# Behind attention: weight transposes split in two, residual sums, roundings and evictions shared among engines

**Trace summary.** The page is one execution under the profiler, slowest core; times in us unless marked ns, Lnnn a source line. Parts: engine busy times, 40 slices in busy tenths (PEclk is TensorE's granted clock), DMA queues, the critical chain, the costliest instruction groups (busy, mean ns, idle before and its releaser), DMA issues.

```text
span 432.0 us, 8308 instructions
## 1 busy us (share of the span) xinstructions
PE 324.4 (75%) x3209; PEld 268.8 (62%) x3209; DVE 296.0 (69%) x566; ACT 237.9 (55%) x366; POOL 121.3 (28%) x189
## 2 busy tenths in 40 slices
PE   7889747778879999987722999999998000059997
PEld 7577546356768888877402888877886000048886
DVE  5689987784775566653996533348999999953331
ACT  1466655965656766676266133339985399033330
POOL 7413520872853796842102520000000000000000
PEclk9999968998999999996955899999999555559999
DMA  9990242181345444100000000000000000001111
GB/s 182 371 392 23 74 170 75 37 171 36 75 102 107 93 105 90 35 4 2 0 1 0 2 0 0 0 0 0 0 0 2 0 0 0 1 0 49 61 49 49
DMA packets 21477, 25.43 MB, mean 59 GB/s; under 512 B 9105, under 2 KB 18322, under 8 KB 21410
## 3 DMA queue, kind: packets, MB, share of 16 engines
q1 hardware_dynamic: 17698, 24.32, 20.9%
q10 hardware_dynamic: 3712, 0.60, 1.0%
q0 software_dynamic: 32, 0.03, 0.0%
HBM read 12.59 MB, written 4.46 MB: 39 GB/s over the span
## 4 chain that ended last, share of the span: by engine, by line
DVE 41%; PE 40%; ACT 5%; issue 5%; DMA 4%; SPq 3%; POOL 1%; ACTq 0%; POOLq 0%; DVEq 0%
PE ps L1610 11%; PE ps L1636 11%; PE ps L1478 5%; PE ps L1466 4%; DVE arena L1279 3%; DVE mxs L1280 3%; DVE arena L1238 3%; DVE mxs L1242 3%; DMA arena<-in_x 3%; DVE arena L1103 3%; DVE negm L1097 3%; DVE st L939 3%; DVE mxs L1247 2%; DVE mxs L957 2%; PE ps L1450 2%
## 5 line engine op out<-in xcount | busy, mean ns | idle before, releaser
L1610 PE MATMUL ps<-arena 128*128 (+1 forms) x384 | 89.1, 394 | 0.8 <-ACT arena L794 0.8
L1610 PEld LDWEIGHTS ps<-arena 128*128 128x128 f32 x384 | 72.6, 190 | 16.9 <-ACT arena L794 2.0
L794 ACT ACTIVATE arena<-ps 128x544 f32 (+1 forms) x48 | 29.7, 623 | 38.9 <-PE ps L1610 38.8
L1636 PE MATMUL ps<-arena 128*128 128x256 f32 x204 | 45.9, 389 | 2.8 <-ACT arena L841 2.8
L1097 DVE TENSOR_REDUCE negm<-ps 128x8 f32<-128x544 f32 x32 | 23.0, 718 | 34.3 <-PE ps L1455 34.3
L1318 PE MATMUL ps<-ident,sc 128*128 128x128 f32 x7 | 2.7, 387 | 58.3 <-DVE sc L1282 32.9
L1636 PEld LDWEIGHTS ps<-arena 128*128 128x128 f32 x204 | 39.9, 196 | 8.8 <-ACT arena L841 3.1
L702 ACT ACTIVATE arena<-arena,sc 128x544 f32<-128x544 f32 x32 | 23.9, 748 | 34.6 <-DVE arena L1103 34.6
L1466 PE MATMUL ps<-ident,arena 128*68 128x128 f32 x256 | 34.2, 278 | 7.2 <-ACT arena L709 7.2
L1318 PEld LDWEIGHTS ps<-ident,sc 128*128 128x128 f32 x7 | 1.1, 161 | 59.8 <-DVE sc L1282 33.1
L1478 PEld LDWEIGHTS ps<-arena 128*64 128x64 f32 x1024 | 33.3, 141 | 6.6 <-issue 6.6
(11 more groups left out here) (215 smaller groups left out, 693.6 us busy)
## 6 DMA issues: line engine op xcount, KB each, us to landing
arena<-arena SPq DMA_DIRECT2D x64, 136.0 KB, 2.9
arena<-in_x SPq DMA_DIRECT2D x3, 768.0 KB, 11.6
h<-token_scratch SPq DMA_DIRECT2D x1, 2176.0 KB, 9.5
out<-h SPq DMA_DIRECT2D x17, 128.0 KB, 1.7
arena<-in_txt SPq DMA_DIRECT2D x1, 1024.0 KB, 11.2
token_scratch<-in_txt SPq DMA_DIRECT2D x1, 1024.0 KB, 9.6
arena<-in_L_tok_W_mlp SPq DMA_DIRECT2D x3, 256.0 KB, 6.4
arena<-in_L_attn_Wqkv SPq DMA_DIRECT2D x1, 768.0 KB, 9.8
```

The costliest lines, as they stand in the source:

```text
L794: act.activation(dst[:, 2 * m:2 * m + 2, bass.ds(GT * n, GT)], ps[:, 2 * m:2 * m + 2, 0:GT], ACT.Copy).then_inc(sem(f"{which}_out"), 1)
L1610: ins = mm(ps[:, 2 * m + a, 0:GT], w[:, c, P * (2 * m + a):P * (2 * m + a + 1)], x2T[:, c, bass.ds(GT * n, GT)], start=c == 0, stop=c == D ...
L1636: ins = mm(ps[:, t % 4, 0:D], up[:, c, P * t:P * (t + 1)], downT[:, c, :], start=c == 0, stop=c == MC - 1)
```

**Starting point.**

- median of 3 runs: 431.37 us (429.99 to 431.47)
- the profiled execution's own time: 433.73 us
- its span: 432.0 us
- mean granted TensorE clock: 0.889 of full speed
- TensorE matmul busy: 324.4 us (75%)
- VectorE busy: 296.0 us (69%)
- ScalarE busy: 237.9 us (55%)
- GpSimd busy: 121.3 us (28%)

**Task.**

```python
def fake_quant(x):                       # attention, 8 bits, one scale for the tensor
    scale = jnp.maximum(jnp.max(jnp.abs(x)) / 127.0, 1e-08)
    return jnp.clip(jnp.round(x / scale), -127.0, 127.0) * scale
def act_qdq(x):                          # feed-forward, 16 bits, one scale for the tensor
    scale = jnp.maximum(jnp.max(jnp.abs(x)) / 32767.0, 1e-12)
    return jnp.clip(jnp.round(x / scale), -32768.0, 32767.0) * scale
...
h = jnp.concatenate([h, txt], axis=1)
# attention: out is softmax(q k) v, all heads side by side
h = h + (fake_quant(out) @ fake_quant(Wproj).T + bproj)
x = act_qdq(_layernorm(h, axis=-1))      # the "second tokens", x2 in the kernel
up = act_qdq(x @ lpbq_dequant(w_up).T)
gate = act_qdq(x @ lpbq_dequant(w_gate).T)
sig = fixed_qdq_u16(jax.nn.sigmoid(gate))
gate = act_qdq(gate * sig)
o = act_qdq(gate * up)
h = h + o @ lpbq_dequant(w_down).T
```

**Change tried.** The weight transposes are split: three groups stay ahead of attention's maximum, three go behind the projection of tile 8. Five residual sums (tiles 3, 5, 7, 10, 12) are made by ScalarE, which scales the product out of PSUM into `att`, and GpSimd, which adds it to h; the order of tiles in VectorE's statistics changes accordingly. TensorE runs 44 dummies behind the last residual and 20 behind the turn of x2's maximum. The nine roundings of x2 go to VectorE (2), ScalarE (4) and GpSimd (3), and the nine evictions to VectorE (5) and ScalarE (4).

```diff
         upT = at(95232, DC * HID).rearrange("p (c o) -> p c o", c=DC)
         downT = at(101376, MC * D).rearrange("p (c o) -> p c o", c=MC)
 
+        att = [at(110592 + 1024 * k, D) for k in range(5)]
+
         gate = at(0, MC * TOK).rearrange("p (m n) -> p m n", m=MC)
         sig = [at(52224 + 6528 * s, MC * GT) for s in (0, 1)]
         sig.append(ffn_w.rearrange("p k f -> p (k f)")[:, 0:MC * GT])
...
         Y_ACT_DONE = 7
         TEXTS, IMGS = (9, 17), [(0, 4), (4, 7), (7, 9)]
         LN2 = [(0, 9), (9, 15), (15, 17)]
+        H2_ACT = (3, 5, 7, 10, 12)
+        H2_DVE = tuple(t for t in range(NT) if t not in H2_ACT)
+        H2_ORDER = [(0, 1, 2, 4, 3, 6, 5, 8, 7), (9, 11, 10, 13, 12, 14), (15, 16)]
         TWOS = [(t, min(t + 2, NT)) for t in range(0, NT, 2)]
+        X2_DVE, X2_ACT, X2_POOL = (1, 8), (0, 2, 4, 6), (3, 5, 7)
+        X2T_DVE, X2T_ACT = (0, 1, 3, 5, 7), (2, 4, 6, 8)
 
         def split(v):
 
...
             for n in Y_POOL:
                 pool.tensor_scalar(o_chunk(n), o_chunk(n), C["io"], MAGIC, ALU.mult, ALU.add).then_inc(
                     sem("o_y_pool"), 1)
+            for k, t in enumerate(H2_ACT):
+                pool.wait_ge(sem("h2_act"), k + 1)
+                pool.tensor_tensor(h[:, t, :], h[:, t, :], att[k], ALU.add).then_inc(sem("h2_pool"), 1)
             pool.wait_ge(sem("ix2"), 1)
-            for a, b in TWOS[1::2]:
+            for n in X2_POOL:
+                a, b = TWOS[n]
                 pool.tensor_scalar(x2[:, a:b, :], x2[:, a:b, :], C["ix2"], MAGIC, ALU.mult, ALU.add).then_inc(
                     sem("x2_y_pool"), 1)
 
-            pool.wait_ge(sem("x2T"), len(TWOS))
+            pool.wait_ge(sem("x2T"), len(X2T_DVE))
+            pool.wait_ge(sem("x2T_act"), len(X2T_ACT))
             for part in range(4):
                 ffn_weight(2, part)
 
...
                     :, 512 * (n % 3):512 * (n % 3 + 1)], ps[:, 4 + n % 3, :], ACT.Copy).then_inc(sem("ffnwT"), 1)
 
 
-            for n in range(6):
+            for n in range(3):
                 ffn_wT(n)
 
             act.wait_ge(sem("io"), 1)
...
 
             for n in range(1, CK, 2):
                 out_oT(n)
+            def attended(k):
+                act.wait_ge(sem("proj_mm"), H2_ACT[k] + 1)
+                act.activation(att[k], ps[:, H2_ACT[k] % 4, 0:D], ACT.Copy, scale=C["sop"]).then_inc(sem("h2_act"), 1)
+
+            act.wait_ge(sem("sop"), 1)
+            for k in (0, 1, 2):
+                attended(k)
+            for n in range(3, 6):
+                ffn_wT(n)
+            for k in (3, 4):
+                attended(k)
             for n, (a, b) in enumerate(LN2):
                 root("mv_x2", b, L0 + a, L0 + b)
                 act.wait_ge(sem("rstd"), 14 + n)
...
             act.wait_ge(sem("preload"), 3)
             act.activation(C["spare"], C["one"], ACT.Sigmoid).then_inc(sem("preload"), 1)
             act.wait_ge(sem("ix2"), 1)
-            for a, b in TWOS[::2]:
+            for n in X2_ACT:
+                a, b = TWOS[n]
                 act.activation(x2[:, a:b, :], x2[:, a:b, :], ACT.Identity, bias=C["magic"],
                                scale=C["ix2"]).then_inc(sem("x2_y"), 1)
+            for n in X2T_ACT:
+                a, b = TWOS[n]
+                act.wait_ge(sem("x2_T"), n + 1)
+                act.activation(x2T[:, :, P * a:P * b],
+                               ps[:, 4 + n % 4, 0:2 * P * (b - a)].rearrange("p (c n) -> p c n", c=DC),
+                               ACT.Identity, bias=C["nmagic"]).then_inc(sem("x2T_act"), 1)
 
 
             def out_ffn(which, dst, n, m, first):
...
             for n in Y_DVE:
                 V.tensor_scalar(o_chunk(n), o_chunk(n), C["io"], MAGIC, ALU.mult, ALU.add).then_inc(
                     sem("o_y_dve"), 1)
-            chain(V.tensor_tensor(C["sop"], C["so"], C["sproj"], ALU.mult))
+            V.tensor_tensor(C["sop"], C["so"], C["sproj"], ALU.mult).then_inc(sem("sop"), 1)
 
             def tail_oT():
                 dve.wait_ge(sem("oT_mm"), 1)
...
                 V.scalar_tensor_tensor(h[:, t, :], ps[:, t % 4, 0:D], C["sop"], h[:, t, :], ALU.mult,
                                        ALU.add).then_inc(sem("h2"), 1)
 
+            def h2_stats(t):
+                if t in H2_ACT:
+                    dve.wait_ge(sem("h2_pool"), H2_ACT.index(t) + 1)
+                else:
+                    dve.wait_ge(sem("h2"), H2_DVE.index(t) + 1)
+                stats("x2", t)
+
+            dve.wait_ge(sem("sop"), 1)
             for n, (a, b) in enumerate(LN2):
-                for t in range(a, b):
-                    residual(t)
-                    if t > a:
-                        dve.wait_ge(sem("h2"), t)
-                        stats("x2", t - 1)
-                    if t > a + 1:
-                        mean_var("x2", t - 2, t - 1)
-                dve.wait_ge(sem("h2"), b)
-                stats("x2", b - 1)
-                if b - a > 1:
-                    mean_var("x2", b - 2, b - 1)
-                mean_var("x2", b - 1, b)
+                tiles = H2_ORDER[n]
+                for k, t in enumerate(tiles):
+                    if t in H2_DVE:
+                        residual(t)
+                    if k > 0:
+                        h2_stats(tiles[k - 1])
+                    if k > 1:
+                        mean_var("x2", tiles[k - 2], a + k - 1)
+                h2_stats(tiles[-1])
+                mean_var("x2", tiles[-2], b - 1)
+                mean_var("x2", tiles[-1], b)
                 rstd(14 + n, L0 + a, L0 + b)
                 if n:
                     ln_max("x2", n - 1, *LN2[n - 1], LN2[n - 1][1])
...
             V.tensor_reduce(C["am4"], mxs[:, 0:len(LN2)], axis=AX.X, op=ALU.max).then_inc(sem("x2_max"), 1)
             spread_max("am4", 7)
             scale("am4", "sx2", "ix2", 32767.0, 1e-12).then_inc(sem("ix2"), 1)
-            for n, (a, b) in enumerate(TWOS):
+            dve.wait_ge(sem("ix2"), 1)
+            for n in X2_DVE:
+                a, b = TWOS[n]
+                V.tensor_scalar(x2[:, a:b, :], x2[:, a:b, :], C["ix2"], MAGIC, ALU.mult, ALU.add).then_inc(
+                    sem("x2_y_dve"), 1)
+            for n in X2T_DVE:
+                a, b = TWOS[n]
                 dve.wait_ge(sem("x2_T"), n + 1)
                 V.tensor_scalar(x2T[:, :, P * a:P * b],
                                 ps[:, 4 + n % 4, 0:2 * P * (b - a)].rearrange("p (c n) -> p c n", c=DC),
...
                     ins = tr(ps[:, 4 + n % 3, P * q:P * (q + 1)], w[:, r, P * c:P * (c + 1)], ident[:, :])
                 ins.then_inc(sem("ffnw_mm"), 1)
 
-            for n in range(6):
+            for n in range(3):
                 ffn_wT(n)
 
             turn_max("am3", "o_maxed", 7)
-            pe.wait_ge(sem("ffnwT"), 6)
+            pe.wait_ge(sem("ffnwT"), 3)
             pe.wait_ge(sem("o_y_dve"), 1)
             for j in (0, 1):
                 ins = tr(ps[:, 4, P * j:P * (j + 1)],
...
                 else:
                     pe.wait_ge(sem("o8_dve"), n // 2 + 2)
 
+            def h2_free(t):
+                if t in H2_ACT:
+                    pe.wait_ge(sem("h2_act"), H2_ACT.index(t) + 1)
+                else:
+                    pe.wait_ge(sem("h2"), H2_DVE.index(t) + 1)
+
             for n in range(CK):
                 o_T(n)
             for t in range(NT):
...
                     if n:
                         o8_ready(n - 1)
                 if t >= 4:
-                    pe.wait_ge(sem("h2"), t - 3)
+                    h2_free(t - 4)
                 for j in (0, 1):
                     ins = mm(ps[:, t % 4, 0:D], o8T[:, j, P * t:P * (t + 1)], wprojT[:, j, :], start=j == 0,
                              stop=j == 1)
                 ins.then_inc(sem("proj_mm"), 1)
-
-            pe.wait_ge(sem("h2"), NT)
+                if t == 8:
+                    o8_ready(6)
+                    o8_ready(7)
+                    for n in range(3, 6):
+                        ffn_wT(n)
+
+            pe.wait_ge(sem("h2"), len(H2_DVE))
+            pe.wait_ge(sem("ffnwT"), 6)
+            dummies(44)
             turn_max("am4", "x2_max", 7)
+            dummies(20)
+            def x2T_free(n):
+                if n in X2T_DVE:
+                    pe.wait_ge(sem("x2T"), X2T_DVE.index(n) + 1)
+                else:
+                    pe.wait_ge(sem("x2T_act"), X2T_ACT.index(n) + 1)
+
             for n, (a, b) in enumerate(TWOS):
-                pe.wait_ge(sem(("x2_y", "x2_y_pool")[n % 2]), n // 2 + 1)
+                for key, mine in (("x2_y_dve", X2_DVE), ("x2_y", X2_ACT), ("x2_y_pool", X2_POOL)):
+                    if n in mine:
+                        pe.wait_ge(sem(key), mine.index(n) + 1)
                 if n >= 4:
-                    pe.wait_ge(sem("x2T"), n - 3)
+                    x2T_free(n - 4)
                 for c in range(DC):
                     for t in range(a, b):
                         col = P * ((b - a) * c + t - a)
...
```

(3 more changed lines are left out.)

**Effect.** Change in run time: -1.2%.

The changed kernel takes 425.53 us (median of 4 runs, 424.28 to 427.65), the kernel before 430.80 us beside it. The ratio is 0.9879, 95% interval 0.9848 to 0.991: 5.3 us less, between 3.9 and 6.5. The forecast was counted down from 431.37 us, and beside the changed kernel the kernel before took 0.57 us less than that, which is more than the 0.3 us.

The account below looks back on a forecast made before the run. One engine at a time was taken to bound the kernel between the last attention step and the gate matmuls. Gains of 1.2, 0.7 and 1.9 us sum to 3.8, less 0.3 for queues: 427.9 us, range 425.8 to 430.3.

Parts of the forecast that it names:

- Weight transposes: Ahead of attention's maximum: 12 fewer transposes take 2.5 us off the path, 1.3 us is given back, net 1.2 us.
- The give-back: Token transposes behind the weight transposes: expected at 1.2 GHz with half the busy stretch gone, returning 1.3 us.
- The other term: Weight transposes ahead of attention's maximum: 12 fewer save half of 5.02 us, 2.5 us.
- Residual sums: Five sums of 0.37 us leave VectorE; ScalarE's first root about 0.5 us late, second group gains 0.2, net 0.7 us.
- Second tokens: Transposes of x2: clock up after 44 dummies, evictions on two engines, end about 4.4 us after beginning, net 1.9 us.
- The deduction of 0.3 us for queues in front of ScalarE: Taken off the 3.8 us sum of gains, for queues ahead of ScalarE.
- Moved weight transposes at no cost: The moved weight transposes fall where TensorE waits for VectorE, costing nothing.
- The way to the other side: Clock low through both transpose rows, ScalarE's queue delaying both roots by more than VectorE saves: about 432 us.

**Why the prediction missed: right direction, two gains too small.**

The forecast was 3.5 us faster with a range that ended at 425.8 us, 5.6 us below the 431.37 us that it started from; the measured gain is 5.3 us (3.9 to 6.5), to 425.53 us from 430.80. So 0.57 us of the distance to the forecast is the kernel before, measured lower this time, and 1.8 us is gains that were sized too small. The main cause of the shorter time is three shortenings of one serial path between attention and the gate matmuls, of about two microseconds each: putting the parts back one at a time into the changed kernel cost 2.3 us for the weight transposes (427.81 us), 1.9 us for the dummies (427.40 us) and 1.6 us for the residual sums (427.14 us), against 425.53 us. Each of these three times has an interval that overlaps that of the changed kernel, so the times alone don't settle the split. In the traces, which resolve it better, the same three lengthen the stretch from the last attention matmuls to the gate matmuls by 2.08, 1.70 and 1.69 us. In the profile without the dummies, 1.43 of the 1.70 us was the 34 transposes of x2, which took 5.50 us in place of 4.07 with their first 3.3 us at 1.2 GHz. The sharing of roundings and evictions of the second tokens is worth nothing measurable in time (425.47 us without it) and 0.34 us in the trace.

- **Weight transposes: the saving right, the loss at the clock wrong (1.2 us forecast, 2.1 measured).** The prediction took 2.5 us off the path, half of 24 transposes in 5.02 us, and gave 1.3 us back, because TensorE's clock would now stay at 1.2 GHz through the token transposes behind. The give-back is the step that failed: with 12 transposes ahead, in the profile of the changed kernel, the granted clock was 1.00 from 190 to 210 us, and the token transposes took 2.11 us for the last sixteen, as before. The other term was sized by a row at the lower clock. At 2.4 GHz twelve transposes take 1.54 us; with all 24 ahead TensorE also waits 0.54 us for ScalarE, which can't evict until its table load of 1.28 us is over. The two together are 2.08 us, which is all that putting the transposes back cost in the trace.
- **A row of one execution is not a typical one.** The clock had fallen at about 195.5 and 193.6 us in the two profiles of the kernel before, yet not in the two variants that issue the same 24 transposes there, the kernel before with nothing but the dummies added and the changed kernel with the transposes put back (1.00 throughout, 3.04 us of transposes where the fall makes it 5.02). The fall starts before any instruction of the change and costs the first profile 2.2 us: from the start of the last attention matmuls to attention's scale 8.17 us (195.52 to 203.69) against 5.95 us with the transposes put back. The stretch to the gate matmuls shrank by 8.4 us between the profiles before and after, 6.2 without this fall, while the medians differ by 5.3. A fall in every execution of the kernel before and in none of the variant with only the dummies added would make that variant 4.5 us faster; it was 1.0 us faster, between 0.4 and 2.3. The Trainium skill, "TensorE: Matmul & The Clock Gate", Part 1, says that the activity window runs freely against the kernel, so the same kernel changes its clock at different points from run to run. The rises agree: over eight profiles the clock rose between 3.2 and 5.1 us after the dense row before the x2 transposes, or the transposes themselves, began. On the fall, two falls in two against none in six neither confirm nor exclude it; the cause is open.
- **Residual sums: 0.7 us forecast, 1.7 measured.** The step that failed is that ScalarE, with three weight evictions and two scalings ahead of its first root, would be half a microsecond late for it. It took 1.57 us for the three weight evictions and 0.89 us for the last two scalings, and was done 0.33 us before VectorE's last mean. The first group so kept its whole 1.17 us, three sums of 0.37 us and a little more. The second group went as forecast, 0.25 us for a forecast of 0.2: ScalarE's nine normalizations, 4.53 us, fill it and now stand on the chain. The rest, some 0.25 us, lies behind the second root: with the sums back the dummies ended 0.28 us after x2's maximum was known, because the clock rose only when they were over, and the turn of the maximum lost about 0.15 us to that, which is no gain of the sums. (The forecast's own terms add up to 0.8 us: three sums in the first group, 1.1, less 0.5, and 0.2.)
- **Second tokens: nearly the size (1.9 us forecast), but for another reason.** From the moment x2's maximum is known to the end of its transposes it was 8.7 and 8.6 us in the two profiles of the kernel before, 7.9 us with roundings and evictions shared but no dummies, 6.5 us with dummies alone, and 6.2 us with both, 2.4 to 2.5 us less. The prediction was right that 44 dummies end about when the maximum comes and that the clock is then up (4.16 us, ending 0.26 us before the maximum's last reduction). That fit was partly luck: in three variants of the changed kernel, with the transposes, the sums or the shares put back, the clock rose 4.4 to 5.1 us after the dummies began and not 3.2, and they took 4.71 to 4.87 us and ended 0.1 to 0.3 us behind the maximum. It was wrong to have the evictions on two engines set the length. With all nine on VectorE, 0.69 us each, the transposes still took 4.33 us, as the last evictions run next to the first gate matmuls, which read only what the first two wrote.
- **The deduction of 0.3 us for queues in front of ScalarE** has nothing in the trace to stand for it.
- **Moved weight transposes at no cost: right.** The twelve ran in 1.50 us between the projection tiles, and VectorE had no wait there.
- **The way to the other side,** a slower kernel at 432 us, needed the clock low through both rows of transposes and both roots late. Neither came.

**What to carry to other kernels.**

In a serial stretch between two dense ones, look for the engine that idles ahead of a short dense burst and ask at which clock that burst runs: here 64 unread matmuls in otherwise idle time were worth some 1.9 us (1.7 in the trace), and the more elaborate sharing of the burst's surroundings nothing measurable. Before a term is sized by a row at the lower clock, see whether the clock there is reached in every execution; a second profile of a kernel that shares those instructions tells. A row of unread matmuls that stands ahead of an awaited signal takes longer when the clock rises later (4.16 to 4.87 us here for the same 44), and what runs past the signal is paid. When work is moved from in front of a wait, count not only its own time but also the waits that it has by itself, such as for an eviction behind a table load.

**What the runs showed of the hardware that was not expected.**

- The granted clock fell from 1.0 to 0.5 at the end of attention in both profiles of one kernel and in none of six others, all of which issue the same TensorE instructions up to there.
- From the start of a dense row of TensorE work behind a nearly idle stretch to the rise of the clock it took 3.2 us in the changed kernel (220.74 to about 224.0 us) and in the kernel with the dummies alone, 3.3 us without dummies (227.12 to about 230.4), 4.4 to 5.1 us in the three other variants, and 5.0 and 4.8 us in the two profiles of the kernel before (234.92 to about 239.9 in the first). How long such a row runs slow differs from one profile to the next by up to 2 us.
- The profiled starts of one and the same instruction late in attention lay between 193.57 and 198.41 us over eight profiles, 4.8 us apart, which is nearly as large as the whole effect of the change.
